# Moving the low parts of the attention contexts behind q's low part on VectorE, in every even slot

## The edit

In even slots from the fifth on, the call `ctx_low`, which makes the low parts of a pair's contexts, moves from behind the maxima and the turn freed there to behind `next_q`, which makes the low part of the next head's q. In the last even slot (62) it stood there already.

```diff
                     for p in late[head]:
                         free_bank(p)
-                    if n % 2 == 0 and 2 < head < G * N - 2:
-                        ctx_low(head // 2 - 2, done_b, done_h)
                     if g > G - 2:
                         gap_ffn(n)
                     reciprocal(head, par, 0)
...
                     divide(head, par, 1)
                     if n < N - 1 or g < G - 1:
                         next_q(g, n)
-                    if head == G * N - 2:
+                    if n % 2 == 0 and head > 2:
                         ctx_low(head // 2 - 2, done_b, done_h)
                     reciprocal(head, par, 2)
```

## The computation

```python
q = einsum('bsh,he->bse', x, w_q).reshape(b, sq, 4, 4, 128)      # 4 groups of 4 heads
k, v = split(einsum('bsh,he->bse', x, w_kv), 2)                  # one k and one v per group
scores = einsum('bqgpd,bkgd->bqgpk', q, k) * 128 ** -0.5
probs = softmax(where(causal, scores, -inf))
ctx = einsum('bqgpk,bkgd->bqgpd', probs, v)
x = layernorm(x + einsum('bse,eh->bsh', ctx, w_dense))
# W_up, W_gate, W_down are made ternary: clip(round(w / mean|w|), -1, 1) * mean|w|
hidden = silu(x @ W_up.T) * (x @ W_gate.T)                       # 2048 wide
x = layernorm(x + hidden @ W_down.T)
```

## The kernel as it stood

| | |
|---|---|
| median of 3 runs | 1034.99 us (1032.6 to 1035.61) |
| the profiled execution | 1035.75 us, span 1033.9 us |
| TensorE (PE) busy | 1018.9 us, 99% |
| VectorE (DVE) busy | 817.4 us, 79% |
| ScalarE (ACT) busy | 515.7 us, 50% |
| GpSimd (POOL) busy | 478.2 us, 46% |

### Profiler output for the unedited kernel

How to read it: one execution, slowest core, us unless ns; L and a number is a source line. 1 busy time by engine, 2 the same in 40 slices (tenths; PEclk the granted TensorE clock), 3 DMA queues, 4 the chain that set the end, 5 groups by cost and what they waited for, 6 DMA issues and landing times.

```text
span 1033.9 us, 15022 instructions
## 1 busy us (share of the span) xinstructions
PE 1018.9 (99%) x4774; PEld 853.1 (83%) x4774; DVE 817.4 (79%) x2217; ACT 515.7 (50%) x1234; POOL 478.2 (46%) x370
## 2 busy tenths in 40 slices
PE   9999999999999999999999999999999999999997
PEld 7888888888888888888888887788888878888885
DVE  6789597888898888988888997866467596488776
ACT  6665465656556656556545454552423442242433
POOL 5344233524523524523524643541379665667632
PEclk9999999999999999999999999999999999999999
DMA  8987686687667576667575545601021012011013
GB/s 264 305 271 233 202 244 207 205 252 194 186 192 195 164 232 184 185 192 192 157 213 149 148 126 169 170 21 42 1 82 42 1 41 77 5 42 44 8 42 122
DMA packets 95807, 149.89 MB, mean 145 GB/s; under 512 B 9200, under 2 KB 60400, under 8 KB 95728
## 3 DMA queue, kind: packets, MB, share of 16 engines
q1 hardware_dynamic: 88816, 136.35, 45.2%
q10 hardware_dynamic: 6912, 12.59, 4.2%
HBM read 94.37 MB, written 54.53 MB: 144 GB/s over the span
## 4 chain that ended last, share of the span: by engine, by line
PE 83%; DVE 11%; issue 3%; POOL 2%; DMA 1%; ACT 1%; POOLq 0%; SPq 0%; DVEq 0%; ACTq 0%
PE ps L1610 61%; PE ps L1849 10%; PE ps L1644 9%; DVE probs L1307 2%; DVE turned L1318 2%; DVE mid_lo L1165 1%; DVE stats L1216 1%; POOL raw L713 1%; DVE probs L1340 1%; PE ps L1781 1%; PE ps L1666 1%; POOL work L820 1%; DVE work L1468 1%; DVE qt_lo L1165 1%; DMA fraw<-in_w_gate 1%
## 5 line engine op out<-in xcount | busy, mean ns | idle before, releaser
L689 POOL TENSOR_TENSOR pt_lo<-pt_lo,pt_hi 128x512 fp32r<-128x512 f32 (+1 forms) x128 | 200.5, 1593 | 292.7 <-ACT pt_hi L954 290.8
L1063 ACT ACTIVATE probs<-probs,negmax 128x128 f32<-128x128 f32 (+3 forms) x256 | 141.9, 557 | 104.2 <-DVE negmax L1345 104.2
L1610 PE MATMUL ps<-xt_hi,wa_hi 128*128 128x512 f32 x348 | 136.2, 391 | 0.6 <-DVE raw L1291 0.6
L1318 DVE STREAM_TRANSPOSE turned<-probs 128x256 f32<-128x256 f32 (+1 forms) x384 | 133.6, 378 | 4.0 <-DMA aside<-turned 1.8
L1610 PE MATMUL ps<-xt_lo,wa_hi 128*128 128x512 f32 x348 | 136.4, 392 | 0.0
L1610 PE MATMUL ps<-xt_hi,wa_lo 128*128 128x512 f32 x348 | 136.0, 391 | 0.0
L1307 DVE TENSOR_SCALAR probs<-probs,rinv 128x128 f32<-128x128 f32 (+3 forms) x256 | 134.3, 546 | 0.0
L954 ACT CAST pt_hi<-pt_lo 128x512 fp32r<-128x512 f32 (+1 forms) x128 | 86.8, 727 | 40.5 <-DMA pt_lo<-aside 40.4
L1340 DVE CUSTOM_DVE_ANT_0 probs<-ps,mask 128x256 f32<-128x256 f32 (+2 forms) x192 | 103.8, 551 | 3.2 <-PE ps L1610 1.0
L713 POOL TENSOR_SCALAR raw<-fraw,nthr 128x512 f32<-128x512 f32 x48 | 85.3, 1784 | 38.0 <-issue 19.8
L1610 PE MATMUL ps<-wd_hi,mid_hi 128*128 128x512 f32 x256 | 100.0, 391 | 1.1 <-DVE xt_lo L1165 0.8
(11 more groups left out here) (256 smaller groups left out, 2311.4 us busy)
## 6 DMA issues: line engine op xcount, KB each, us to landing
aside<-turned SPq DMA_DIRECT2D x64, 640.0 KB, 3.6
pt_lo<-aside SPq DMA_DIRECT2D x256, 160.0 KB, 4.0
v_aside<-stage SPq DMA_DIRECT2D x16, 512.0 KB, 5.0
vals<-v_aside SPq DMA_DIRECT2D x64, 128.0 KB, 4.8
resid<-in_x_t SPq DMA_DIRECT2D x16, 256.0 KB, 5.5
raw<-in_w_q SPq DMA_DIRECT2D x16, 256.0 KB, 5.7
fraw<-in_w_up ACTq DMA_DIRECT2D x16, 256.0 KB, 4.9
raw<-in_w_dense SPq DMA_DIRECT2D x16, 256.0 KB, 4.7
```

The costliest lines, as they stand in the source:

```text
L689: nc.gpsimd.tensor_tensor(to, to.bitcast(F32), in_quarters(pt_hi[:, par, :], lo, hi).bitcast(F32), ALU.subtract).then_inc(pt_split, 1)
L1063: nc.scalar.activation(t, t, ACT.Exp, bias=negmax[:, n % 2, i:i + 1], scale=SCALE, accum_out=rowsum[:, n % 2, i:i + 1]).then_inc(exp_done, 1)
L1318: last = nc.vector.transpose(to, probs[:, at:at + P * len(js)].rearrange("p (j kb k) -> p j kb k", kb=4, k=32))
L1610: last = mm(bank_ap, w, v, start=n == 0, stop=n == len(terms) - 1)
```

## Timing with the edit

Slower: a run takes 0.58% more time than it did.

The change makes the kernel slower: 1039.89 us (1039.59 to 1041.45, 6 runs) against 1033.92 us (1032.34 to 1036.68) for the kernel before, a ratio of 1.0058 with a 95% interval of 1.0048 to 1.0069, about 6 us. The profiled execution of after took 1039.72 us with a span of 1037.9 us; that of before, 1035.75 us, was one of its longer runs, so the two traces show 4.0 us of the 6.

A forecast was written before the change was run, and what follows sets the result against it. The prediction took TensorE to set the end. Its terms, -0.5 for the q wait, +0.94 for the later addition and about +0.8 for the division, sum to about +1.2 us: 1036.2 us, between 1034.0 and 1038.6.

The forecast's parts named there:

- Only after 600 us can the order of VectorE's work show: From 50 to 600 us earlier VectorE work saves nothing; only in the next 60 us, with TensorE idle 4.2, can order show.
- The low part of the next head's q is held by its high part, and a gap opens on VectorE: In head 60, q's low part moves only from 625.13 to about 624.74; VectorE waits, and the slot's rest ends 0.94 us later.
- A gain of about 0.5 us, kept of the 1.0 us wait for q before slot 59: Before head 59, TensorE's 1.0 us wait for q's low part should go; VectorE stays behind, so 0.5 us counts as kept.
- The wait in slot 60 grows by 0.94 us and about 0.8 more through the last division: TensorE's 1.9 us wait for the residual addition grows 0.94 us, plus about 0.8 if the last division meets GpSimd's work.

## Looking back

### Why the prediction was wrong

The attention runs in 64 slots, one for each head. In most slots TensorE also computes one to four tiles, called turns, alternately in two PSUM banks. VectorE frees the banks, that of an output tile by adding it to the residual, for many of them at the end of its own slot. The main cause of the longer time is that the moved subtractions push this addition back, and that TensorE stands waiting for just this addition in the changed slots with three turns (8, 12 and 60). With the new place in those three slots alone the kernel took 1038.36 us, with it in slot 60 alone 1037.8, and with the old place put back in those three slots 1035.19, against 1033.18 before and 1039.89 with the whole change. With the context low parts moved still later, behind the additions, it took 1031.89 us: it is the time of the addition that counts. Between the traces of before and after, slots 8 and 12 lost 1.9 us and slot 60 lost 2.3.

The prediction was 1036.2 us, 1.2 us more than the 1034.99 us known then, in a range of 1034.0 to 1038.6.

- **Only after 600 us can the order of VectorE's work show, since TensorE is busy for 549.66 of the 550 us before: wrong.** This is the step that failed first. A busy TensorE shows that little can be gained, not that nothing can be lost. The waits for the addition in slots 8 and 12 were 0.34 us and none before, and became 1.40 and 0.56 us; by the start of slot 13 TensorE had lost 1.9 us (it went from 0.60 us ahead of the other trace to 1.30 behind). The slack there was almost nil, and the prediction put this term at nothing without looking for it.
- **The low part of the next head's q is held by its high part, and a gap opens on VectorE: right.** q's low part came 0.31 us earlier in slot 60 instead of 0.39, and VectorE's waits for exponentials rose from 13.9 to 38.3 us.
- **A gain of about 0.5 us, kept of the 1.0 us wait for q before slot 59: wrong.** The wait went, and slot 58 took 1.17 us less. But slot 57 lost 0.85 us first and slot 59 0.7 us after it, 0.56 of it in a wait for GpSimd's subtraction, so the three slots lost 0.4 us together. The wait is absent from all three traces with slot 58 changed, but also from one of the four without (a second profile of the kernel before), so it is likely but not shown that the change removed it.
- **The wait in slot 60 grows by 0.94 us and about 0.8 more through the last division: the mechanism was right, the size a little low.** It grew by 2.2 us, from 1.89 to 4.12. VectorE's addition stood 1.0 us later in its slot through the gap and 0.9 through the division, which met GpSimd and took 1.33 us instead of 0.44; and the slot itself began 0.4 us later behind TensorE's.
- **What follows that wait: left out.** Behind the longer wait TensorE ran at 1.2 GHz for some 3 us, which costs about 1.7 us. Both profiles of the kernel before have this stretch too, so it is no part of the 4.0 us between the traces, which are 1.9 + 0.4 + 2.3 us less 0.6 us of a start that was earlier in the trace of the change. The medians lie 6 us apart, and not 4, as the runs of before are of two kinds: of 22, 15 had a mean clock of 0.998 or more and were about 3 us shorter than the other seven; with the change all six runs had a lower mean. That the shorter runs lack the low stretch is inferred from these means, not seen in a trace. If so, it is 1.7 of the 3 us between the two kinds.

What stays open is why a wait of about 1.9 us is followed by a low clock in some executions of the kernel before and, by the means, not in others; what the other 1.3 us between the two kinds are; and the 2 us that the kernel with three slots put back still lost.

### What to carry to other kernels

When work is moved behind a wait, look at what stands at the end of the same engine's program for that slot, and who waits for it. An instruction that fills another engine's latency can be free where it stands, and delays whatever stands behind it where it is put. An engine that is always busy has no visible waits, so the slack of each buffer that it reuses must be read before calling a delay harmless. And where a wait grows on TensorE, read the clock behind it in several runs before pricing it.

### What was not expected of the hardware

- A wait of TensorE was followed by a stretch of low clock that cost 1.6 us or more. In the traces the clock was at half for some 3 us after waits of 1.9, 2.2, 3.7 and 4.1 us, and at full after one of 0.84 us. After the last of these the next slot took 11.30 us, after the 1.9 us 12.89. With the subtractions moved in slot 60 alone the clock was low for over 6 us and the slot took 13.76. The Trainium skill, TensorE: Matmul & The Clock Gate, section "What's actually happening", says that the gate is set by how busy TensorE has been recently; the traces agree, as each drop came at or right behind the wait.
- A division of 128x512 took 0.44 us alone and 1.33 us when GpSimd's subtraction had started 0.22 us ahead of it.
